# An attention and expert kernel: scoring two units ahead, one value product for two heads, and four identity products in each unit

## What was changed

- TensorE scores unit n+2 in iteration n (two ahead); VectorE and ScalarE follow: `masked` of n+2, `exponential` and `normalize` of n+1. There are six probability tiles where there were four.
- Keys are turned per unit (three transposes) three units ahead, all in bank 5, with a ring of three kT tiles.
- `values(n)` handles both groups of a unit in one product: 128 columns of `kv_t` are the weights and 256 columns of pT stream; the two off-diagonal quarters of the result aren't used. The result has a bank for each item, 4 and 7, and `oT_copy` picks the two used parts of an item with two copies of 64 partitions.
- `choose` is cut in three: `read_logits` and `rank` at place 3, `choose` (the rest) at place 0 of the pair after, `weigh` at place 1. `places`, `logits` and `project_o` move from place 1 to place 2, `turn_q` from 2 to 1.
- `keep_busy(4)` stands in each iteration between the score and `turn_p`: four f32 products of `ident` with `ident` (128x128 by 128 columns) into unused columns of bank 5.
- The mask is made by one instruction instead of two; `MASKED` is 2**60 and is folded into the query scale.
- On GpSimd the gather of the item's last piece of own rows (`gather_own`) goes ahead of `list_entry` and of the wait for the cache rows.

```diff
+        def gather_own(pool, q):
+            c, rows = NCH - 1, KCH[NCH - 1]
+            at = q * NCH + c
+            pool.indirect_dma_start(kv_t[q % KVB][0:rows, c, :], None, kv_dram, bass.IndirectOffsetOnAxis(own_new[0:rows, at:at + 1], 0),
+                                    bounds_check=TOK - 1, oob_is_err=False).then_inc(kv_gathered[q % KVB], 16)
...
                     gather_cache(pool, q)
+                    gather_own(pool, q)
                     if p >= LISTED_BEHIND:
...
-                    pool.wait_ge(kv_gathered[q % KVB], q // KVB * GATHERS + 16 * 2)
+                    pool.wait_ge(kv_gathered[q % KVB], q // KVB * GATHERS + 16 * 3)
...
+                def turn_k(n):
+                    q, gp = n // 2, n % 2
+                    if gp == 0:
+                        pe.wait_ge(kv_gathered[q % KVB], (q // KVB + 1) * GATHERS)
+                    if n >= 1:
+                        pe.wait_ge(kT_ready, n)
+                    for c, rows in enumerate(KCH):
+                        mm = pe.transpose(bk(5)[:, c * P:c * P + rows], kv_t[q % KVB][0:rows, c, gp * P:(gp + 1) * P], ident[0:rows, 0:rows])
...
+                def values(n):
+                    q, gp = n // 2, n % 2
+                    pe.wait_ge(pT_ready, 2 * n + 2)
+                    if gp == 0 and q >= 2:
+                        pe.wait_ge(oT_ready, q - 1)
+                    v = (G + 2 * gp) * HD
                     for c, rows in enumerate(KCH):
+                        mm = pe.matmul(bk(O_BANKS[q % 2])[:, gp * 2 * P:(gp + 1) * 2 * P], kv_t[q % KVB][0:rows, c, v:v + 2 * HD],
+                                       pT[0:rows, n % 2, c, :, :].rearrange("p g t -> p (g t)"), start=(c == 0), stop=(c == NCH - 1))
...
+                def keep_busy(times):
+                    for _ in range(times):
+                        pe.matmul(bk(5)[:, NCH * P:(NCH + 1) * P], ident[:, :], ident[:, :], start=True, stop=True)
...
                 for n in range(UNITS):
+                    if n + 2 < UNITS:
+                        score(n + 2)
+                    if at == 1 and p + 1 < PAIRS:
+                        if p >= 2:
+                            pe.wait_ge(y_ready, p - 1)
                         turn_q(p + 1)
+                    if at == 3 and p >= 1:
+                        pe.wait_ge(lg_read, p)
+                    keep_busy(4)
                     turn_p(2 * n)
                     turn_p(2 * n + 1)
+                    if n + 3 < UNITS:
+                        turn_k(n + 3)
                     if n >= 1:
+                        values(n - 1)
+                    if at == 2 and p >= 1:
+                        pe.wait_ge(kT_ready, min(n + 4, UNITS))
                         if p >= 2:
                             places(p - 2)
                         logits(p - 1)
+                        if p + 1 < PAIRS:
+                            pe.wait_ge(qT_ready, 2 * p + 4)
                         project_o(p - 1)
...
                 def oT_copy(q):
+                    act.wait_ge(o_ps, q + 1)
+                    if q >= 2:
+                        act.wait_ge(y_ps, q // 2)
+                    for g in range(2):
+                        rows = slice(g * HD, (g + 1) * HD)
...
+                    if n + 1 < UNITS:
+                        exponential(2 * n + 2)
+                        exponential(2 * n + 3)
+                    if at == 1:
+                        if p + 1 < PAIRS:
+                            qT_copy(p + 1)
+                        if p >= 1:
+                            oT_copy(2 * p - 1)
                     pT_copy(2 * n)
                     pT_copy(2 * n + 1)
+                    if n + 3 < UNITS:
+                        kT_copy(n + 3)
...
+                    if at == 3 and p >= 1:
                         if p >= 2:
                             place_entry(p - 2)
+                        read_logits(p - 1)
+                    if n + 2 < UNITS:
+                        masked(2 * n + 4)
+                        masked(2 * n + 5)
+                    if n + 1 < UNITS:
+                        normalize(2 * n + 2)
+                        normalize(2 * n + 3)
+                    if at == 1 and p + 1 < PAIRS:
                         qT_copy(p + 1)
+                    if n + 3 < UNITS:
+                        kT_copy(n + 3)
+                    if n % 2 == 0 and n // 2 + 2 < B:
+                        make_mask(n // 2 + 2)
+                    if at == 0 and p >= 2:
+                        choose(p - 2)
+                    if at == 1 and p >= 2:
+                        weigh(p - 2)
+                    if at == 3 and p >= 1:
+                        rank(p - 1)
```

More of the change, by code:

```diff
@@ L351, in bass_adaln_ffn_kernel @@
         qT_lo = place("qT_lo", (P, 2, 2, 2, C), F32R)
[L352 to L355, removed]
+        kT_lo = place("kT_lo", (P, KRING, KEYS), F32R)
+        prob = [place(f"prob{r}", (P, KEYS)) for r in range(5)] + [prob_5]
+        PROBS = len(prob)
+        pT = place("pT", (P, 2, NCH, 2, P))
         ab = place("ab", (P, 2, E))
@@ L1655, in _ @@
                 pe.wait_ge(wr_ready, 1)
[L1656 to L1659, removed]
+                for n in range(2):
+                    turn_k(n)
+                    score(n)
+                turn_k(2)
                 for n in range(UNITS):
[L1662 to L1675, removed]
+                    p, at = n // 4, n % 4
+                    if n + 2 < UNITS:
[3 more added lines that the diff above has]
+                            pe.wait_ge(y_ready, p - 1)
                         turn_q(p + 1)
+                    if at == 3 and p >= 1:
+                        pe.wait_ge(lg_read, p)
+                    keep_busy(4)
                     turn_p(2 * n)
                     turn_p(2 * n + 1)
+                    if n + 3 < UNITS:
+                        turn_k(n + 3)
                     if n >= 1:
[L1680 to L1683, removed]
+                        values(n - 1)
+                    if at == 2 and p >= 1:
+                        pe.wait_ge(kT_ready, min(n + 4, UNITS))
                         if p >= 2:
@@ L1733, in _, with kT_copy @@
             def _(act):
[L1734 to L1737, removed]
+                def kT_copy(n):
+                    act.wait_ge(kT_ps, n + 1)
+                    act.activation(kT_hi[:, n % KRING, :], bk(5)[:, 0:KEYS], ACT.Copy).then_inc(kT_hi_ready, 1)
                 def qT_copy(p):
@@ L1931, in _ @@
                 dve.wait_ge(l1_consts, L1_CONSTS)
-                kT_copy(0, 0)
-                masked(0)
-                masked(1)
-                kT_copy(0, 1)
-                for n in range(UNITS):
-                    p, at, more = n // 4, n % 4, n // 4 + 1 < PAIRS
-                    if at == 2:
-                        normalize(2 * n)
-                        normalize(2 * n + 1)
-                        masked(2 * n + 2)
-                        masked(2 * n + 3)
-                    else:
-                        for s in (2 * n, 2 * n + 1):
-                            normalize(s)
-                            if n + 1 < UNITS:
-                                masked(s + 2)
-                    if at == 0 and p >= 2:
-                        weigh(p - 2)
-                    if at == 1:
+                for n in range(2):
+                    kT_copy(n)
+                    masked(2 * n)
+                    masked(2 * n + 1)
@@ L1971, in _ @@
                 final = PAIRS - 1
+                choose(final - 1)
                 weigh(final - 1)
@@ L1974, in _ @@
                 read_logits(final)
+                rank(final)
                 choose(final)
```

160 lines of the change are left out of this document (65 added, 95 removed).

## The program it belongs to

```python
pos = kv_lens[:, None] + jnp.arange(Tx)
scores = jnp.einsum('bghtd,bgsd->bghts', qg, k_all) * SCALE
allowed = (kpos <= pos) & (kpos > pos - WINDOW)          # WINDOW = 256
p = softmax(where(allowed, scores, -inf))
o = jnp.einsum('bghts,bgsd->bghtd', p, v_all)            # 8 heads on 4 key/value groups of 64
y = o @ Wo                                               # per token, 512 wide
logits = clip(y @ gate_w.T, -50, 50)
top_w, top_idx = top_k(logits, 2);  rw = softmax(top_w)
out = y @ W.T + contributions of the two chosen experts
```

## The kernel as it stood

| | |
|---|---|
| median of 3 runs | 1237.12 us (1231.78 to 1240.38) |
| the profiled execution | 1237.26 us; its span 1235.7 us, 15748 instructions |
| mean granted TensorE clock | 0.812 |
| TensorE busy | 1050.6 us (85%) |
| VectorE busy | 673.4 us (54%) |
| ScalarE busy | 379.8 us (31%) |
| GpSimd busy | 436.7 us (35%) |

### Its profile

One profiled execution on the slowest core, in us unless ns is written; L12 is line 12 of the kernel. 1 busy time (PEld: TensorE's weight loads), 2 busy tenths in 40 slices (PEclk: granted clock), 3 DMA queues, 4 the chain that ended last, 5 costly groups with the idle time before them and its releaser, 6 DMA issues.

```text
span 1235.7 us, 15748 instructions
## 1 busy us (share of the span) xinstructions
PE 1050.6 (85%) x4469; PEld 712.5 (58%) x4469; DVE 673.4 (54%) x1892; ACT 379.8 (31%) x820; POOL 436.7 (35%) x500
## 2 busy tenths in 40 slices
PE   4899999999999906788988888888898885996995
PEld 4787577578478405455555555555555553775774
DVE  5655897787797773744344444444433434342332
ACT  3422422322332623733333333333332321111110
POOL 3213344444300534232233433333333402454452
PEclk7699999999999955677666677777766667998998
DMA  8364421321400524312111121112121102562451
GB/s 240 135 242 150 188 76 27 94 57 9 125 35 1 188 78 135 112 56 60 54 50 52 52 60 56 57 47 60 56 59 47 50 1 67 146 185 81 138 186 37
DMA packets 66362, 109.67 MB, mean 89 GB/s; under 512 B 29811, under 2 KB 31107, under 8 KB 66158
## 3 DMA queue, kind: packets, MB, share of 16 engines
q0 software_dynamic: 30368, 54.88, 15.4%
q1 hardware_dynamic: 34974, 52.14, 12.9%
q10 hardware_dynamic: 944, 1.74, 0.5%
HBM read 97.40 MB, written 37.49 MB: 109 GB/s over the span
## 4 chain that ended last, share of the span: by engine, by line
PE 40%; DVE 8%; DMA 5%; issue 4%; ACT 3%; POOL 1%; POOLq 0%; DVEq 0%; SPq 0%
PE bank L1616 11%; PE bank L1631 8%; PE bank L1605 6%; DMA y_in<-yx_dram,mine 4%; PE bank L1720 4%; PE bank L1574 3%; PE bank L1625 2%; DVE prob L1860 2%; PE bank L1596 1%; DVE kT_lo L1828 1%; DVE experts_lo L1919 1%; PE bank L1710 1%; PE bank L1582 1%; ACT pT L1760 1%; ACT oT L1770 1%
## 5 line engine op out<-in xcount | busy, mean ns | idle before, releaser
L1616 PE MATMUL bank<-pT,kv_t 128*64 128x128 f32 (+1 forms) x768 | 171.1, 363 | 0.0
L549 POOL DMA_INDIRECT kv_t<-in_kv_cache,own_cache x64 | 65.6, 1025 | 233.5 <-PE bank L1616 220.4
L1605 PE MATMUL bank<-ident,prob 128*128 128x128 f32 (+1 forms) x384 | 87.6, 359 | 70.7 <-DVE prob L1860 67.5
L1616 PEld LDWEIGHTS bank<-pT,kv_t 128*64 128x64 f32 (+1 forms) x768 | 102.3, 173 | 66.9 <-issue 56.9
L557 POOL DMA_INDIRECT kv_t<-kv_dram,own_new x96 | 97.8, 1018 | 102.5 <-DMA kv_t<-in_kv_cache,own_cache 66.3
L1853 DVE CUSTOM_DVE_ANT_0 prob<-bank,mask 128x320 f32<-128x320 f32 x128 | 60.6, 483 | 107.1 <-PE bank L1596 101.6
L730 PE MATMUL bank<-wqkv,x1T 128*128 128x512 f32 x256 | 112.1, 593 | 1.3 <-ACT x1T L836 1.3
L1605 PEld LDWEIGHTS bank<-ident,prob 128*128 128x128 f32 (+1 forms) x384 | 47.4, 160 | 103.6 <-DVE prob L1860 92.0
L1631 PE MATMUL bank<-wo,oT 128*128 128x512 f32 x128 | 102.9, 979 | 0.0
L1760 ACT ACTIVATE pT<-bank 128x384 f32<-128x384 f32 x128 | 61.3, 494 | 123.8 <-PE bank L1605 83.8
L730 PEld LDWEIGHTS bank<-wqkv,x1T 128*128 128x128 f32 x256 | 47.7, 190 | 57.4 <-issue 57.4
(11 more groups left out here) (311 smaller groups left out, 2137.8 us busy)
## 6 DMA issues: line engine op xcount, KB each, us to landing
table_dram<-wexp POOLq DMA_DIRECT2D x16, 512.0 KB, 2.9
xr<-in_x SPq DMA_DIRECT2D x4, 1024.0 KB, 6.2
yx_dram<-x SPq DMA_DIRECT2D x16, 256.0 KB, 2.2
q_dram<-q_out SPq DMA_DIRECT2D x16, 256.0 KB, 2.0
kv_dram<-kv_out SPq DMA_DIRECT2D x16, 256.0 KB, 2.3
early_stage<-table_dram SPq DMA_DIRECT2D x8, 512.0 KB, 4.2
q_t<-q_dram SPq DMA_DIRECT2D x16, 256.0 KB
stage<-table_dram SPq DMA_DIRECT2D x16, 256.0 KB
```

The lines of the kernel that those rows point to most:

```text
L549: pool.indirect_dma_start(kv_t[q % KVB][:, c, :], None, kv_cache, bass.IndirectOffsetOnAxis(own_cache[:, at:at + 1], 0), bounds_check=POOL ...
L1605: mm = pe.transpose(bk(2 + s % 2)[0:rows, c * P:(c + 1) * P], prob[:, s % PROBS, c * P:c * P + rows], ident[:, :])
L1616: mm = pe.matmul(bk(4)[g * HD:(g + 1) * HD, (2 * b + gp) * P:(2 * b + gp + 1) * P], kv_t[(2 * p + b) % KVB][0:rows, c, v:v + HD], pT[0:row ...
```

## Expected

TensorE was taken to bound the attention loop, through idle time and, more, a slow clock. The sum: 1237.3 - 4 (pair 0) - 14 x (34.1 - 23.0) - 9 (loop's end) = 1069 us, range 1050 to 1085, chance 0.62.

## On the chip

New time over old: 0.8669, so faster.

The changed kernel takes 1070.76 us (median of 4 runs, 1067.18 to 1073.76), the kernel before, run beside it, 1234.45 (1230.45 to 1240.38). The ratio is 0.8669, with a 95% interval of 0.8618 to 0.8721: 13% less time. The profiled execution has a span of 1067.0 us.

What follows compares the result with a forecast made beforehand.

Steps and rivals of the forecast that it cites:

- two costs, idle and slow time: Attention loop before the change: TensorE idle 72 of 554 us, and three fifths of each pair at 1.2 GHz, the larger cost.
- 23.0 us a pair: Steady loop: 22.2 us of TensorE work at full clock plus 0.8 of waits, against 34.1 before; bounds 21.9 and 26.1.
- Values: Six wide value products a unit on TensorE: 1.40 us, between 1.34 (twice L676's 0.112) and 1.88 (twice the old 0.157).
- the sign of 0.22 to 0.25: Sign that the forecast is right: value products in the loop 0.22 to 0.25 us apart, start to start.
- Identity products: `keep_busy` in every unit: eight instructions at 0.112 us, 0.89 us, free only where TensorE would wait there anyway.
- Waits: TensorE waits that stay in the loop, from the kT_lo chain and VectorE's later `choose`: 0.2 us a unit, 0.8 a pair.
- Pair 0: Loop's first pair: scoring ahead hides part of a unit's own chain, a gain of 4 us (0 to 7).
- the other end: Last values to the loop's end: 27.4 us before, 18.4 at full clock with 1 for waits, a gain of 9.
- The clock falling behind the logits (1): Clock still falls once a pair at `places` and `logits`: 2.1 us a pair, 1100 us in all; chance 0.10.
- TensorE waiting elsewhere (2): TensorE waits for kT_lo, with one bank for keys, or the gathers: 26.1 us a pair, 1112 us; chance 0.13.
- Weight loads that aren't hidden (3): Loading 128 weight columns costs another 0.11 us per instruction on TensorE, 6.2 a pair: 1162 us; chance 0.05.
- A clock near 0.7 or 0.5 (4, 5): Loop clock swings on at 0.70 (1190 us, chance 0.06) or stays at 0.50 (1381 us, chance 0.03).

Runs made afterwards that it cites:

- the first experiment: The identity products (`keep_busy`) taken out of the changed kernel, all else as changed: 1032.94 us, ratio 0.8352 to the kernel before.

## Afterwards

### Why the prediction was right, point by point

**The mechanism.** The prediction named two costs, idle and slow time, and said the second is the larger. The identity products in the old order show that almost pure: the clock goes from 0.69 to 1.00 and the pair from 34.1 to 27.4 us, although 3.6 us of work were added to it. Of the 4.6 us from there to 22.76, the pauses that were left are 2.1 (26 of 340 us) and the wide values 1.36; the other 1.2 I have not traced.

**The sum.** 23.0 us a pair were forecast and 22.76 measured (23.09 with pair 1, from the values at 517.79 to the same mark 14 pairs later at 841.00). But the terms were off, and the errors cancel; that the total came within 2 us is in part luck:
- Values: 1.40 forecast, 1.69 measured, start to start where no score follows, 0.28 per instruction (at the loop's end, with no turned keys ahead, 1.58 and 0.26: 844.78 to 846.36). That is between L676's doubled 0.112 and the old 0.157 doubled, which were the bounds; I took the wrong end, and the sign of 0.22 to 0.25 did not come.

```profile
713.65 1.76 PE L1628 MATMUL bank<-pT,kv_t 128*128 128x256 f32 x6
715.34 0.40 PE L1649 MATMUL bank<-ab,tri 128*128 128x16 f32 x2
```

- Identity products: 0.89 forecast, 1.00 in the unit above; 0.112 for each that is added, the rest at their edges.
- Score and `turn_p`: 0.64 and 0.65 against 0.69 and 0.75. And the next score starts 1.14 us after the values do, ahead of the last, 64-row value product: values and score together take 2.12 (836.72 to 838.84), not 2.33.
- Waits: 0.8 a pair were put down, none were there. The chain of 1.5 us to `kT_lo`, set against 1.4 of values, had 2.12 us of values and score, and identity products too, to hide behind.

**The ends.** Pair 0: a gain of 4; the values that start at 521.75 by the chain in the earlier trace rows start at 521.68 in the order of time, and now at 517.79, a gain of 3.9. Counted from the first score (481.04 and 481.52) it is 4.4; among the profiles here the first score lies anywhere from 476.8 to 484.5, so this term can't be read to better than a few us. The bounds reached from 0 to 7, since ScalarE's splitting fills that stretch: VectorE and ScalarE are busy 19.03 and 18.43 of 20 us from 500 to 520, and behind it comes the one wait that was not forecast, 3.32 us at the score for `kT_lo`:

```profile
517.79 1.76 PE L1628 MATMUL bank<-pT,kv_t 128*128 128x256 f32 x6
522.87 0.41 PE L1608 MATMUL bank<-kT_hi,qT_hi 64*128 64x320 f32 x2 [3.32 <-DVE kT_lo L1849]
```

Behind this pause the clock fell, although identity products follow it at 524.00:

```profile
524.00:526.00 2.00, 2.00 (x12) 1.97 (x11) 1.93 (x10) 1.29 (x4) 1.69 (x2) 0.53 0.72 173
526.00:528.00 2.00, 2.00 (x10) 1.54 (x9) 0.36 (x2) 1.21 (x3) 0.03 (x1) 0.61 0.35 122
```

The two make the first of the 14 pairs 27.5 us long and the mean 23.09. At the other end 18.4 us were forecast, and from 841.00 to 859.29 are 18.3.

**The rivals.** The clock falling behind the logits (1) came true once, at the very end, as in the earlier trace rows; in the 14 pairs of the loop it did not, though with narrow values it did (700.92 above):

```profile
859.29 0.40 PE L1649 MATMUL bank<-ab,tri 128*128 128x16 f32 x2
...
861.13 5.38 PE L1643 MATMUL bank<-wo,oT 128*128 128x512 f32 x8
```

TensorE waiting elsewhere (2) is refuted by 304.69 busy us of 305. Weight loads that aren't hidden (3) are refuted by the doubled identity products: 0.112 an instruction at full clock, not 0.22. This rival was also the rule of the Trainium skill ("TensorE: Matmul & The Clock Gate", Part 3, The mechanism), that a load overlaps running matmuls only where row groups differ; ident on ident uses the same rows, and here its loads cost nothing that can be seen (the same section also lets a load go ahead into a background weight buffer, which these runs don't contradict). A clock near 0.7 or 0.5 (4, 5) was not there.

**What the prediction did not ask.** It costed the identity products nearly right, at 3.6 us a pair (4.0 by the unit above), and called them free only where TensorE would wait anyway; it did not go on to ask whether the new order leaves such waits. Of its own sum it could: 22.2 us of products and 0.8 of waits is a pair with no room for 3.6 us of filling. The pair without them takes 20.5 us, of which 1.1 are waits (13.8 of 260 us): 2.3 us off each of 16 pairs is 37, and 38 were measured. It also said that nothing on SyncE's queue changes place; that holds for the queue's order, but `y_copy` comes later, `store_y` with it, and the load behind that: 0.2 us of waiting in the changed kernel, and the 7.1 us seen when the identity products were gone. That the later part of `choose` should hold up `kT_lo` by some 0.4 us was not seen: in one part it made the same 22.77 us.

### What to carry to other kernels

Where a profile shows an engine at half clock behind short pauses, two remedies exist: fill the pauses with work for nothing, or remove them by starting the late step earlier. The filling is a quick test of what the clock costs (here 91 us), but once the order has no pauses it is a plain cost (here 38 us), so measure each alone before keeping both. And when a sum of terms comes out right, look at the terms: here a value term 0.3 us a unit too small was paid for by waits and overlaps that were counted too pessimistically.

### What the runs showed of the hardware

- Transposes held the granted clock nearly as products did, 0.98 against 1.00 over 340 us, and 1144 against 1147 us in all. The Trainium skill ("TensorE: Matmul & The Clock Gate", Part 4) says that in transpose mode the full clock doesn't engage, since it doesn't count as busy in the same way; these runs do not agree, if the program's transposes run in that mode. The profile lists both kinds as MATMUL, a transpose as one instruction and an f32 product as two.
- A pause of 1.42 us was followed by 13 us at a mean clock of 0.61, and in the first experiment `project_o` took 5.38 us some 9 us behind a pause of 1.39, with the products of 16 and 8 columns in between. After the 2.0 us of the earlier trace rows the clock was 0.50 with no such product in between. And with narrow values one `project_o` took 5.38 us behind such products with no pause at all (700.92). Whether idle time and thin products add up was not tried.
- With 128 weight columns and 128 moving ones an instruction took 0.112 us, with 256 moving ones 0.26 to 0.28, not twice 0.112. What the other 0.04 to 0.06 us is, I did not find out.
- The trace shows a score product (837.86) starting ahead of the value product that was issued before it (838.10). They use 64 rows each. By the kernel the value product reads partitions 0 to 63, and of the two score products of a kind one reads 0 to 63 and the other 64 to 127; which of the two started here the trace doesn't say.
